# Row numbers on ScalarE, residual bias on GpSimd, a tanh gate and four scatter buffers in a mixture-of-experts kernel

### What is the reference?

```python
def _L0_ffn_ref(x, Wg, W1, b1, Wo, bo):          # x: (8, 256, 256), E = 8, H = 512
    gate_scores = softmax(einsum('btd,ed->bte', x, Wg))
    topk_val, topk_idx = top_k(gate_scores, 2)
    topk_val = topk_val / (topk_val.sum(-1) + EPS)
    comb = (one_hot(topk_idx, E) * topk_val[..., None]).sum(-2)
    out = 0
    for e in range(E):
        a, b = split(einsum('btd,hd->bth', x, W1[e]) + b1[e], 2)
        out = out + (einsum('bth,dh->btd', a * sigmoid(b), Wo) + bo) * comb[..., e:e+1]
    return out
h = h + _L0_ffn_ref(_layernorm(h), ...)
```

### Which lines change?

The row numbers go to ScalarE, in three operations, each waiting for the one before: the square of expert minus tile's expert, its tanh (0 or 1), and the token's number added (the constants get 0.25 added). They stand behind the high part of the next tile. The sigmoid becomes a tanh: a * sigmoid(b) is half of a * (1 + tanh(b/2)), and the weights take the half. The product goes into the buffer of a, of which there are four, with four scatter semaphores. All output bias goes to GpSimd, in four operations per 128 rows: eight of these blocks between the last scatters of the loop, eight behind them. The token numbers are copied into the rows before they are normalised.

```diff
+        def e_place(j, p):                      # ScalarE
+            at = ds(j, 1)
+            act.activation(off_by[:, p:p + 1], e_in[:, p, D:D + 1], ACT.Square, bias=neg_tile_e[:, at]).then_inc(S["e_off_made"], 1)
+            act.wait_ge(S["e_off_made"], 2 * j + 1)
+            act.activation(off_by[:, p:p + 1], off_by[:, p:p + 1], ACT.Tanh, scale=16.0).then_inc(S["e_off_made"], 1)
+            act.wait_ge(S["e_off_made"], 2 * j + 2)
+            act.activation(e_row[:, at], off_by[:, p:p + 1], ACT.Identity, bias=e_in[:, p, D + 1:D + 2]).then_inc(S["e_row_made"], 1)
...
-            act.activation(e_b[:, p], e_b[:, p], ACT.Sigmoid).then_inc(S["e_sig_made"], 1)
+            act.activation(e_b[:, p], e_b[:, p], ACT.Tanh, scale=0.5).then_inc(S["e_sig_made"], 1)
...
         def two_tiles(i):                       # ScalarE
             e_high(2 * i + 1, 1)
+            e_place(2 * i, 0)
             e_sigmoid(2 * i, 0)
             e_high(2 * i + 2, 0)
+            e_place(2 * i + 1, 1)
             e_sigmoid(2 * i + 1, 1)
...
+        def c_bias(t):                          # GpSimd
+            for half in range(2):
+                if t or half:
+                    pool.wait_ge(S["c_biased"], 2 * t + half)
+                pool.tensor_scalar(bias_part, bo_all[:, half * P:(half + 1) * P], wsum[:, t:t + 1], None, ALU.mult)\
+                    .then_inc(S["c_bias_part"], 1)
+                pool.wait_ge(S["c_bias_part"], 2 * t + half + 1)
+                row = res_in[:, t * D + half * P:t * D + (half + 1) * P]
+                pool.tensor_tensor(row, row, bias_part, ALU.add).then_inc(S["c_biased"], 1)
...
         def e_low(j, p):                        # VectorE
             dve.wait_ge(S["e_hi"], j + 1)
-            at = ds(j, 1)
-            dve.scalar_tensor_tensor(e_row[:, at], e_in[:, p, D:D + 1], tile_e[:, at], e_in[:, p, D + 1:D + 2],
-                                     ALU.not_equal, ALU.add).then_inc(S["e_row_made"], 1)
             dve.tensor_tensor(xT_e[:, p, 1], ps_et[p][:, 0:KD * P].rearrange("p (k n) -> p k n", k=KD),
                               xT_e[:, p, 0].bitcast(F32), ALU.subtract).then_inc(S["e_split"], 1)
 
-        def e_gate(j, p, stored, first=False):
+        def e_gate(j, p, b, stored, first=False):
...
-            dve.tensor_tensor(e_a[:, p], ps_a[p][:, :], b1_all[:, ds(off, H)], ALU.add).then_inc(S["e_a_read"], 1)
+            if not first:
+                dve.wait_ge(e_stored[b], stored)
+            dve.tensor_tensor(e_a[b], ps_a[p][:, :], b1_all[:, ds(off, H)], ALU.add).then_inc(S["e_a_read"], 1)
             dve.wait_ge(S["e_a_read"], j + 1)
             dve.wait_ge(S["e_sig_made"], j + 1)
-            if not first:
-                dve.wait_ge(e_stored[p], stored)
-            dve.tensor_tensor(e_out[:, p], e_a[:, p], e_b[:, p], ALU.mult).then_inc(S["e_out_made"], 1)
+            dve.scalar_tensor_tensor(e_a[b], e_b[:, p], 1.0, e_a[b], ALU.add, ALU.mult).then_inc(S["e_out_made"], 1)
```

More of the change, by code:

```diff
@@ L74, in shape_constants @@
     c[9:18, C_HALO + 1] = 1.0
-    c[:, C_TOKEN:C_TOKEN + TILES] = TOP * (np.arange(TILES) * P + r[:, None])
+    c[:, C_TOKEN:C_TOKEN + TILES] = TOP * (np.arange(TILES) * P + r[:, None]) + 0.25
     return c
@@ L85, in pad_rows @@
     rows[:, D] = -1.0
-    rows[:, D + 1] = TOP * (TILES * P + np.arange(PADS * P))
+    rows[:, D + 1] = TOP * (TILES * P + np.arange(PADS * P)) + 0.25
     return rows
@@ L175, in _build @@
     wo_raw = wo_raw_all[:, :].rearrange("p (k e) -> p k e", k=KH)
-    e_out = work[:, 4096:4096 + 2 * H].rearrange("p (b h) -> p b h", b=2)
     tile_e = work[:, 5128:5128 + MAX_TILES]
@@ L180, in _build @@
     e_b = e_b_all[:, :].rearrange("p (b h) -> p b h", b=2)
-    e_a = e_a_all[:, :].rearrange("p (b h) -> p b h", b=2)
+    e_a = [a[:, n * H:(n + 1) * H] for a in (e_a_all[:, :], work[:, 4096:4096 + 2 * H]) for n in range(2)]
     xT = sb("xT", [P, 2 * KD * SIZE], F32R)
@@ L189, in _build @@
     ident = cst[:, C_ID:C_ID + P]
+    bias_part = cst[:, C_MASK:C_MASK + P]
     before = sb("before", [P, P], BF16)
@@ L231, in _build @@
     tab_b = sb("tab_b", [1, MAX_TILES], I32)
+    off_by = mv[:, 0, 0, :]
+    neg_tile_e = cst[:, C_UP - TILES - 2 - MAX_TILES:C_UP - TILES - 2]
     tab_pad = sb("tab_pad", [1, 3], I32)
     of_later = work[0:1, 5207:5210]
-    real_i, real_at = (work[0:1, 5210 + n * 2:5212 + n * 2].bitcast(I32) for n in range(2))
+    real_f = work[0:1, 5210:5214]
+    real_i, real_at = (sb(name, [1, 4], I32) for name in ("real_i", "real_at"))
     pad_f = work[0:1, 5214:5214 + EXPERTS]
@@ L256, in _build @@
         "s_done masked_made probs_made pT_done pT_made pv_done srec_made h2_made mv2_made rstd2_made xn2_made "
-        "xn2T_done xn2T_made gate_done gate_read logit_made gexp_made hits_made rank_done rank_read places_made "
-        "res_made wsum_made counts_made e_row_made count_done tables_made b1_in wo_in wo_hi wo_split w1_hi_made w1_lo_made "
+        "xn2T_done xn2T_made gate_done gate_read logit_made gexp_made hits_made rank_done rank_read places_made tokens_set "
+        "wsum_made counts_made e_off_made e_row_made count_done tables_made b1_in wo_in wo_hi wo_split w1_hi_made w1_lo_made "
         "e_T e_hi e_split e_b_done e_a_done e_b_made e_sig_made e_a_read e_out_made "
-        "c_res c_res_late c_biased c_first c_sum c_T c_hi c_split c_y c_out dve_step pool_step").split()}
+        "c_res c_res_late c_biased c_bias_part c_first c_sum c_T c_hi c_split c_y c_out dve_step pool_step").split()}
     padded = [sem(f"padded{i}") for i in range(2)]
@@ L266, in _build @@
     e_loaded = [sem(f"e_loaded{i}") for i in range(2)]
-    e_stored = [sem(f"e_stored{i}") for i in range(2)]
+    e_stored = [sem(f"e_stored{i}") for i in range(4)]
     c_loaded = [sem(f"c_loaded{i}") for i in range(NB)]
@@ L370, in _ @@
         for s in range(STEPS):
-            if s - 3 in range(IMAGES - 4):
+            if live(s - 3):
                 sp.wait_ge(S["h2_made"], 2 * (s - 2))
@@ L391, in _ @@
                 load_b1(range(EXPERTS - 1, EXPERTS))
-            if s >= IMAGES:
-                sp.wait_ge(S["res_made"], 2 * (s - IMAGES + 1))
-                store_residual(s - 4)
         sp.wait_ge(S["pads_set"], 1)
@@ L410, in _ @@
         sp.wait_ge(S["counts_made"], 1)
-        sp.wait_ge(S["res_made"], 8)
-        store_residual(IMAGES - 1)
         for n in range(4):
@@ L429, in _ @@
             load_next(j, j % 2)
-        counts = [sp.value_load(real_at[0:1, p:p + 1], min_val=16 * (LEAST_TILES // 2), max_val=16 * (MAX_TILES + 1) // 2)
-                  for p in range(2)]
-        for p in range(2):
+        counts = [sp.value_load(real_at[0:1, p:p + 1], min_val=16 * (LEAST_TILES // 4), max_val=16 * ((MAX_TILES + 3) // 4))
+                  for p in range(4)]
+        for p in range(4):
             sp.wait_ge(e_stored[p], counts[p])
@@ L555, in _ @@
         first_rows(act, 1)
-        act.wait_ge(S["srec_made"], IMAGES)
-        act.activation(ssum[:, :], nsmax[:, :], ACT.Sigmoid)
         def e_high(j, p, first=False):
@@ L566, in e_high @@
                .then_inc(S["e_hi"], 1)
+        def e_place(j, p):
[5 more added lines that the diff above has]
+            act.activation(e_row[:, at], off_by[:, p:p + 1], ACT.Identity, bias=e_in[:, p, D + 1:D + 2]).then_inc(S["e_row_made"], 1)
         def e_sigmoid(j, p):
             act.wait_ge(S["e_b_made"], j + 1)
-            act.activation(e_b[:, p], e_b[:, p], ACT.Sigmoid).then_inc(S["e_sig_made"], 1)
+            act.activation(e_b[:, p], e_b[:, p], ACT.Tanh, scale=0.5).then_inc(S["e_sig_made"], 1)
         e_high(0, 0, True)
         e_high(1, 1, True)
+        e_place(0, 0)
         e_sigmoid(0, 0)
         e_high(2, 0)
+        e_place(1, 1)
         e_sigmoid(1, 1)
@@ L587, in _ @@
         two_tiles(MAX_TILES // 2 - 1)
+        e_place(MAX_TILES - 1, 0)
         e_sigmoid(MAX_TILES - 1, 0)
@@ L661, in scatter @@
         def scatter(u):
[L662 to L666, removed]
+            pool.wait_ge(S["tokens_set"], u + 1)
             pool.wait_ge(S["places_made"], u + 1)
@@ L672, in scatter, with set_tokens @@
                         xn2[u % NX][:, t, :], None).then_inc(scattered[u % NX], 16)
+        def set_tokens(u):
+            if u >= NX:
+                pool.wait_ge(scattered[u % NX], 64 * (u // NX))
+            pool.tensor_copy(xn2[u % NX][:, :, D + 1], cst[:, C_TOKEN + 2 * u:C_TOKEN + 2 * u + 2]).then_inc(S["tokens_set"], 1)
         for s in range(IMAGES):
@@ L680, in _ @@
                 inverse_deviation(1, s - 2, "mv2_made", "rstd2_made")
+                set_tokens(s - 2)
             for c in SPLIT_AT[s]:
@@ L687, in _ @@
         inverse_deviation(1, u - 1, "mv2_made", "rstd2_made")
+        set_tokens(u - 1)
         split_low(CHUNKS - 4)
@@ L690, in _ @@
         inverse_deviation(1, u, "mv2_made", "rstd2_made")
+        set_tokens(u)
         split_low(CHUNKS - 3)
@@ L702, in _ @@
```

(58 more changed lines are left out.)

### What did one profiled run look like?

How to read it: one execution, slowest core, us unless ns; L and a number is a source line. 1 busy time by engine, 2 the same in 40 slices (tenths; PEclk the granted TensorE clock), 3 DMA queues, 4 the chain that set the end, 5 groups by cost and what they waited for, 6 DMA issues and landing times. The chain is left out here.

```text
span 326.7 us, 6523 instructions
## 1 busy us (share of the span) xinstructions
PE 270.1 (83%) x1507; PEld 228.9 (70%) x1508; DVE 234.7 (72%) x674; ACT 132.0 (40%) x271; POOL 144.1 (44%) x212
## 2 busy tenths in 40 slices
PE   0348999997999987440399999999999999749996
PEld 0326988986989976430278888787777777549996
DVE  4934476886778568565158888887888888747994
ACT  1332667644575473340222233233232333335671
POOL 0007469698788788778313233323233233310000
PEclk9995999999999999655579999999999999958999
DMA  6575375265433801799124444464443543699722
GB/s 196 172 266 195 123 242 160 73 210 169 151 125 95 313 17 65 235 390 305 57 91 134 161 161 134 156 224 142 150 161 120 170 141 117 205 410 385 273 76 69
DMA packets 32882, 57.49 MB, mean 176 GB/s; under 512 B 4766, under 2 KB 23982, under 8 KB 32622
## 3 DMA queue, kind: packets, MB, share of 16 engines
q1 hardware_dynamic: 24256, 39.76, 37.2%
q0 software_dynamic: 4656, 14.46, 11.7%
q10 hardware_dynamic: 3950, 3.04, 3.2%
HBM read 38.45 MB, written 20.63 MB: 181 GB/s over the span
## 5 line engine op out<-in xcount | busy, mean ns | idle before, releaser
L1249 PE MATMUL bank<-w_hi,xT 128*128 x312 | 108.4, 411 | 1.4 <-DVE xT L1009 1.4
L701 POOL DMA_INDIRECT by_token<-work x39 | 38.5, 986 | 94.3 <-DVE work L1007 85.6
L1249 PEld LDWEIGHTS bank<-w_hi,xT 128*128 128x128 f32 x312 | 59.7, 191 | 16.0 <-issue 3.0
L1249 PE MATMUL bank<-w_lo,xT 128*128 x156 | 62.7, 402 | 0.0
L570 ACT ACTIVATE e_b<-e_b 128x512 f32<-128x512 f32 x39 | 24.7, 632 | 86.1 <-DVE e_b L1017 86.1
L1109 PE MATMUL both<-gray_r,front_w 128*128 128x512 f32 x144 | 42.1, 442 | 16.6 <-DVE gray_r L761 16.6
L637 POOL TENSOR_TENSOR w_lo<-w_raw,w_hi 128x256 fp32r<-128x256 f32 x64 | 49.1, 801 | 0.0
L1109 PEld LDWEIGHTS both<-gray_r,front_w 128*128 128x128 f32 x144 | 29.3, 213 | 22.9 <-issue 12.9
L1017 DVE TENSOR_TENSOR e_b<-bank,b_all 128x512 f32<-128x512 f32 x39 | 27.0, 691 | 12.5 <-issue 8.9
L1249 PEld LDWEIGHTS bank<-w_lo,xT 128*128 128x128 f32 x156 | 30.0, 192 | 5.4
L1024 DVE TENSOR_TENSOR work<-e_a,e_b 128x512 f32<-128x512 f32 x39 | 27.0, 693 | 8.4 <-DMA by_token<-work 3.3
(11 more groups left out here) (146 smaller groups left out, 459.0 us busy)
## 6 DMA issues: line engine op xcount, KB each, us to landing
w_raw<-w1T SPq DMA_DIRECT2D x16, 512.0 KB, 4.5
pair<-by_token SPq DMA_DIRECT2D x16, 512.0 KB, 6.2
shared<-x SPq DMA_DIRECT2D x8, 768.0 KB, 6.7
e_in<-rows_in SPq DMA_DIRECT2D x38, 129.0 KB, 2.1
b_all<-b SPq DMA_DIRECT2D x8, 512.0 KB, 8.8
resid<-work SPq DMA_DIRECT2D x8, 256.0 KB, 3.7
work<-resid SPq DMA_DIRECT2D x16, 128.0 KB, 2.4
out<-result ACTq DMA_DIRECT2D x16, 128.0 KB, 1.7
```

The lines of the kernel that those rows point to most:

```text
L701: pool.indirect_dma_start(by_token, bass.IndirectOffsetOnAxis(ap=e_row[:, j:j + 1], axis=0), e_out[:, j % 2, :], None).then_inc(e_stored[j ...
L1249: last = pe.matmul(ps[:, :], xT_e[:, p, g, k, :], (w1_hi, w1_lo)[f][:, ds(off + k * 2 * H + col, H)], start=(n == 0), stop=(n == 3 * KD - 1))
```

### How long did it take before?

| what | value |
|---|---|
| time, median of 3 runs | 328.34 us (327.66 to 329.11) |
| profiled execution | 328.77 us, span 326.7 us |
| TensorE busy | 270.1 us, 83% of the span |
| VectorE busy | 234.7 us, 72% |
| GpSimd busy | 144.1 us, 44% |
| ScalarE busy | 132.0 us, 40% |
| 200 to 220 us (expert loop) | TensorE 20.00 of 20 us, VectorE 16.60, ScalarE 6.32, GpSimd 6.44; granted clock 1.00 |
| 280 to 290 us (end of the loop) | TensorE 4.37 of 10 us; granted clock 0.82 |
| 290 to 300 us (start of the last stage) | TensorE 9.44 of 10 us; granted clock 0.67 |

### Did it help?

The kernel now needs 10.3% more time.

The changed kernel takes 361.81 us (median of 4 runs, 358.86 to 364.03) against 328.0 us (326.22 to 329.11): 1.1031 times as long, 95% interval 1.0935 to 1.1126. The profiled execution took 361.24 us, its span is 359.4 us.

What follows compares the result with a forecast made beforehand. TensorE limits the loop before; after, a row through ScalarE's row number and the load sets each tile, 3.85 us against 3.02. Sum: 328.3 + 30 - 5 - 1, about 352 us, range 338 to 364.

Steps and rivals of the forecast that it cites:

- a ring of one tile: Expert loop: transposes, high part, three ScalarE operations, load and signals in a row, 3.85 us per tile against 3.02.
- The forecast's own way to the other side: Expert loop: load lands before TensorE finishes its products, only gains remain, about 322 us; chance of faster by over 0.5%: 0.07.
- start of the transposes to start of the high part: Expert loop, one period: the transposes of a tile take 0.38 us.
- high part, up to the start of the first small operation: Expert loop, one period: the high part on ScalarE takes 0.36 us.
- three small operations with their waits: Expert loop, row number on ScalarE: three small operations of 0.20 us each.
- load, from issue to landing: Expert loop, one period: the load of a tile takes 2.1 us from issue to landing.
- signals and issue: Expert loop, one period: signals and issue between the operations take about 0.4 us, estimated from gaps.
- What came back at the end of the loop: End of loop: four buffers remove the last VectorE product's 3.3 us scatter wait; with faster first products, 4 to 6 us.
- faster first products of the last stage: Last stage: first twelve matmuls, 2.93 us, ran slowly after the pause; part of the 4 to 6 us given back.
- What came back before the loop: Before the loop: bias work and token copies leaving the path are worth about 1 us.
- GpSimd's bias: Output bias moved to GpSimd: should stay hidden; no separate size given.
- taking the bias additions from VectorE buys nothing in the loop: Expert loop: VectorE has room, so removing the row number and eight bias additions buys nothing by itself.

### Why was the prediction right?

**What made the kernel slower.** The load of a tile waits until the row number of the tile two before it has been made, since both use one buffer. The change moved that number from VectorE to ScalarE and put it behind the high part of the following tile, so the load for tile j+2 was issued only after the transposes of tile j+1, and the transposes of tile j+2 waited for it. That closes a ring of one tile: transposes, high part (ScalarE's copy of the transposed tile), three operations, load. The forecast was that this ring, and no engine's work, would set the time of a tile, and so it was: between 220 and 230 us TensorE stood idle for 0.84 to 0.94 us per tile until the load landed. The forecast's own way to the other side, that the load lands before TensorE has finished its products, did not happen. With the three operations left on ScalarE but placed behind the high part of their own tile, the kernel took 322.56 us in place of 361.81; with the number back on VectorE it took 321.31. In both the loop ran at 3.02 us per tile again, and took 115 us in place of 156.5.

**The size of the ring.** The forecast was 3.85 us per tile (its terms add up to 3.84). The loop's mean is 156.5 / 38 = 4.12, the median step 4.13, and one tile in the middle of the loop, from 220.71 to 224.99 us, took 4.28. The terms against that tile:

| term | forecast, us | measured, us |
|---|---|---|
| start of the transposes to start of the high part | 0.38 | 0.47 |
| high part, up to the start of the first small operation | 0.36 | 0.28 |
| three small operations with their waits | 0.60, waits in the last line | 0.94 |
| load, from issue to landing | 2.1 | 2.33 |
| signals and issue | 0.4 | 0.21 + 0.05 |
| sum | 3.84 | 4.28 |

The term that was most mis-sized is the three operations. Each was taken at 0.20 us, from an operation without a tile as its bias; the two that add a column of a tile took 0.286 and 0.295 us on average, and only the tanh between them 0.203, together 0.78 in place of 0.60. The Trainium skill has such a difference (page "ScalarE: Activation LUTs", section "What ACT_TABLE_LOAD costs"): an operation whose bias is read from a column of a tile takes about 280 ns and 0.833 ns per element, one with constant scale and bias 186 ns and the same per element. This trace agrees: 286 and 295 ns against 203, at one element each. The 2.33 us in the table are those of a load that landed later than most; the median is 2.2, near the 2.1 forecast. The time from the transposes to the high part was 0.09 us more than forecast, the high part up to the first small operation 0.08 less. So the loop lost 38.6 us, 1.02 in each of 38 steps, where 30 were forecast, 0.83 in each of some 36.

**What came back at the end of the loop.** Forecast were 4 to 6 us: the 3.3 that VectorE's last product had waited for a scatter, and the rest from faster first products of the last stage. Measured are 3.1. The wait did go: from the last transposes to the last product it took 320.18 - 313.3 = 6.9 us in place of 10.8. But the first twelve matmuls of the last stage took 2.93 us as before. TensorE still paused ahead of the stage, 2.36 us in place of 5.63, and the granted clock fell again to 0.50, the lower of its two levels, from 322.6 to 329.4 us; from 330 us on it was 1.00. The step that failed is that the slow start hangs on the scatter's wait alone. Nor are all of the 3.1 us there without the slow loop: in the two kernels whose loop ran at 3.02 us per tile again the stretch from the last transposes to the end took 47.4 us (number on VectorE) and 48.0 us (number behind its own tile's high part), 1.8 and 1.2 us less than the 49.2 before. There the last product did not wait for a scatter either, but what follows it took 40.0 and 40.8 us in place of 38.4, and ScalarE waited for the loads of the results, once for 2.80 us.

**What came back before the loop.** About 1 us was forecast, and the first transposes came 2.8 us earlier. Of these, 1.7 us were there at the first scatter of rows (69.63 us in place of 71.29), and two variants of the changed kernel with the same front stage did not have them: their first scatter came at 71.06 and 71.07 us, their first transposes at 157.9 and 158.3. From the first to the last of the 32 scatters of rows it took 79.4 to 79.5 us in the changed kernel and in all three variants of it, and 80.55 before. So what the change gives here is about the 1 us forecast, and the rest is a difference between executions. On the way the change takes bias additions of 128 x 256 off VectorE and moves the copy of the token numbers out of the way of the scatters; which of the two gave more was not tried.

**The sum.** 38.6 - 3.1 - 2.8 = 32.7 us, the difference of the two spans. Forecast were 30 - 5 - 1 = 24. The gains came to nearly the 6 us forecast, though not by the steps forecast, so that this is partly luck. The miss of some 9 us lies in the loop, and the 361.81 us stand near the upper end of the range, 338 to 364.

**What stayed hidden, and what did not.** GpSimd's bias, 32 multiplications and 32 additions of 128 x 128, cost nothing that shows: with the row number on VectorE and the bias on GpSimd the loop took 115.3 us, less than the 117.9 before. The tanh gate and the four buffers cost nothing there either. The forecast that taking the bias additions from VectorE buys nothing in the loop was wrong by a little: in the kernel before, the last 14 steps, among its eight additions (0.48 us each, from 232.2 to 276.0 us), took 44.1 us, and in the two kernels with the bias on GpSimd and an open ring 42.3. The steps ahead of them took 3.02 us before as well, with the old gate and two buffers. The additions alone were not moved in a run. All parts of the change but the row number make the kernel faster together: 321.31 us against 327.24, about 2%, interval 0.9758 to 0.9836.

### What carries over to other kernels?

When a small operation moves to an idle engine, ask what waits for its result, and in which tile of the loop that waiter stands: a buffer's release that slips by one tile can turn two periods of room into one, and then every operation and the whole latency of the load count in each tile. Here the same three operations cost 39 us or next to nothing (361.81 and 322.56 us, against 321.31 without them), by their order in ScalarE's queue. The Trainium skill (page "Perfetto Trace Analysis", section "Optimization Strategy") reads a gap that repeats on the engine that should be full as a possible lack of buffers; here the gap repeated with two buffers and was gone with the same two, once they were let go earlier, so look at the release before adding a buffer.

### What did the runs show that was not expected?

- TensorE kept its full granted clock with a pause in every tile: 1.00 from 220 to 240 us, at 14.93 busy of 20 us and mostly some 0.9 us of waiting per tile. It did not hold in every case: with a fourth small operation in the row, TensorE waited 2.21 us for one late load before 197.31 us, and the granted clock was 0.50 from 197.6 to 200.9 us.
- On GpSimd a 128 x 128 multiplication by a column took longer than the addition of two tiles of that size: medians of 606 and 459 ns (x32 each) in the changed kernel.
- A load of the same 129 KB landed after a median of 2.0 to 2.3 us in the five kernels. In a ring such tenths count in every tile: 38 steps of 0.1 us are 3.8 us.
